# A state-space stage on one core: when ScalarE makes the decays of five states, and which states' products GpSimd makes

## The diff under test

Two lists are changed: `PAIRED` from (5,) to (10,), and `POOLED` from (2, 4, 7, 10, 12) to (2, 4, 6, 8, 12). And ACT makes some decays earlier: at n = 8, ahead of the Silu block, those of 8, 9 and 10; at n = 13, ahead of `softplus`, those of 13, 14 and 15. The copies c_kept stay where they were, so at 9, 10, 14 and 15 ACT does only these. The waits of each decay are the same formulas as before. The number of pooled states, of pairs and of table loads is unchanged.

```diff
-        PAIRED = (5,)
+        PAIRED = (10,)
-        POOLED = (2, 4, 7, 10, 12)
+        POOLED = (2, 4, 6, 8, 12)
...
+                begun = {9: (), 10: (), 14: (), 15: (), 8: (8, 9, 10), 13: (13, 14, 15)}
+                def decay(n, h):
+                    if n in POOLED:
+                        act.wait_ge(s["scan"], done + 2 * n - 1 + h)
+                    else:
+                        act.wait_ge(s["scan"], done + 2 * n - 7 + h if n >= 4 else done)
+                    dst = dbx[h] if n in POOLED else da[h][n % 4]
+                    act.activation(dst[:, :, 1:L + 1], two(dt[u][h][:, :]), ACT.Exp,
+                                   scale=a[:, h, n:n + 1]).then_inc(s["da"], 1)
+                def keep_c(n):
+                    act.wait_ge(s["c"], t * N_SPREAD + place_of_c(n) + 1)
+                    act.wait_ge(s["hc"], done + 2 * (n - 1) if n >= 2 else done)
+                    act.activation(c_kept[n % 2][:, :], c_all[:, 0:W2], ACT.Copy).then_inc(s["c_kept"], 1)
                 for n in range(DS):
-                    for h in HV:
...
+                    now = begun.get(n, (n,))
+                    if not now:
+                        keep_c(n)
+                    for m in now:
+                        decay(m, 0)
+                        if m == n:
+                            keep_c(n)
+                        decay(m, 1)
```

More of the change, by code:

```diff
@@ L913, in tile @@
                 act.wait_ge(s["dt"], 2 * (t + 1))
-                for n in range(DS):
-                    for h in HV:
[L916 to L927, removed]
+                begun = {9: (), 10: (), 14: (), 15: (), 8: (8, 9, 10), 13: (13, 14, 15)}
[11 more added lines that the diff above has]
+                    act.activation(c_kept[n % 2][:, :], c_all[:, 0:W2], ACT.Copy).then_inc(s["c_kept"], 1)
+                for n in range(DS):
+                    now = begun.get(n, (n,))
[6 more added lines that the diff above has]
+                        decay(m, 1)
                     if n + 2 in POOLED:
```

## The program it belongs to

```python
xact = silu(conv1d(x @ in_proj_x))            # 256 channels
dt = softplus(x_dbl[:, :8] @ dt_proj + b)
A = -exp(A_log)                               # 256 channels x 16 states
def step(h, t):
    dt_t, B_t, C_t, x_t = t
    h = h * exp(dt_t[:, :, None] * A) + (dt_t * x_t)[:, :, None] * B_t[:, None, :]
    return h, einsum('bds,bs->bd', h, C_t)    # sum over the 16 states
y = (ys + xact * D) * silu(z)
out = y @ out_proj
```

## The kernel as it stood

| what | value |
|---|---|
| median of 3 runs | 3041.76 us (3034.02 to 3046.06) |
| profiled execution: time | 3040.74 us |
| its span in the profile | 3039.0 us |
| the state-space tiles in the span | about 249 to 833 us |
| granted TensorE clock, mean | 0.882 of full speed |
| busy share of the span | PE 79%, DVE 68%, ACT 41%, POOL 25% |

### Profiler output for the unedited kernel

How to read it: one execution, slowest core, us unless ns; L and a number is a source line. 1 busy time by engine, 2 the same in 40 slices (tenths; PEclk the granted TensorE clock), 3 DMA queues, 4 the chain that set the end, 5 groups by cost and what they waited for, 6 DMA issues and landing times. The chain is left out here.

```text
span 3039.0 us, 44026 instructions
## 1 busy us (share of the span) xinstructions
PE 2402.0 (79%) x16426; PEld 1387.2 (46%) x16426; DVE 2068.4 (68%) x4427; ACT 1234.0 (41%) x1981; POOL 747.4 (25%) x712
## 2 busy tenths in 40 slices
PE   6747777778669999967888888687788888876598
PEld 2232222222234444335666666543466666665343
DVE  2256888888837777658888888613788888883332
ACT  3555555555432222343344443244334443431332
POOL 0005766676700000032222222101222222220000
PEclk9878998898879999988899999779789898986699
DMA  1000000000010000002222222100122222220000
GB/s 34 0 10 0 1 0 0 0 1 0 2 41 0 1 0 1 26 14 39 43 43 43 43 43 43 32 15 1 32 43 43 43 43 43 43 43 17 10 1 28
DMA packets 280818, 65.89 MB, mean 22 GB/s; under 512 B 272968, under 2 KB 274464, under 8 KB 280224
## 3 DMA queue, kind: packets, MB, share of 16 engines
q1 hardware_dynamic: 280608, 63.09, 11.2%
HBM read 44.20 MB, written 18.86 MB: 21 GB/s over the span
## 5 line engine op out<-in xcount | busy, mean ns | idle before, releaser
L949 POOL TENSOR_TENSOR ma_hc<-ma_state,ma_c 128x508 f32<-128x508 f32 x256 | 298.8, 1184 | 243.5 <-DVE ma_state L1048 144.3
L2133 DVE TENSOR_TENSOR fw_lane_x<-fw_lane_x,fw_lane_p 128x126 f32<-128x126 f32 (+22 forms) x992 | 326.8, 329 | 34.0
L2129 DVE TENSOR_TENSOR fw_lane_p<-fw_lane_a,fw_lane_x 128x126 f32<-128x126 f32 (+22 forms) x992 | 277.7, 280 | 29.6
L1712 PE MATMUL fw_p<-fw_w,fw_xs 128*127 128x512 f32 (+1 forms) x512 | 232.8, 589 | 54.0 <-DVE fw_qk L2113 26.3
L838 PE MATMUL ma_ps_y<-ma_hc,const 128*128 128x508 f32 x480 | 261.5, 672 | 16.4 <-POOL ma_hc L949 6.1
L1048 DVE TENSOR_TENSOR_SCAN ma_state<-ma_da,ma_ps_dbx 128x510 f32<-128x510 f32 x176 | 214.2, 1217 | 81.3 <-ACT ma_da L921 51.5
L1148 ACT ACTIVATE ex_sig<-ex_gate,ex_gate_scaled 128x508 f32<-128x508 f32 x128 | 87.6, 684 | 271.6 <-PE ex_gate L1118 271.6
L1674 POOL TENSOR_TENSOR fw_qk<-fw_qk,fw_masks 128x512 f32<-128x512 f32 x64 | 82.2, 1285 | 403.0 <-ACT fw_qk L1968 403.0
L838 PEld LDWEIGHTS ma_ps_y<-ma_hc,const 128*128 128x128 f32 x480 | 97.7, 213 | 154.3 <-issue 111.4
L1649 POOL MEMSET fw_k_rows<- 128x512 f32 x4 | 2.1, 525 | 659.1 <-POOLq L81 659.1
L1712 PEld LDWEIGHTS fw_p<-fw_w,fw_xs 128*127 128x127 f32 x512 | 91.4, 216 | 128.1 <-issue 118.8
(11 more groups left out here) (310 smaller groups left out, 5149.4 us busy)
## 6 DMA issues: line engine op xcount, KB each, us to landing
fw_lane_a<-fw_a_dram SPq DMA_DIRECT2D x64, 256.0 KB, 4.2
fw_a_dram<-fw_a_t SPq DMA_DIRECT2D x128, 64.0 KB, 2.1
fw_x_dram<-fw_lane_x SPq DMA_DIRECT2D x64, 128.0 KB, 2.9
fw_x_rows<-fw_x_dram SPq DMA_DIRECT2D x128, 64.0 KB, 3.2
fw_x_t<-fw_x_dram SPq DMA_DIRECT2D x128, 64.0 KB, 2.7
x_in<-in_x SPq DMA_DIRECT2D x4, 512.0 KB
ex_gate_up<-in_gate_up SPq DMA_DIRECT2D x1, 2048.0 KB
out<-h SPq DMA_DIRECT2D x1, 2032.0 KB, 6.2
```

The costliest lines, as they stand in the source:

```text
L949: pool.tensor_tensor(two(hc[m % 8][:, :]), state[m % 4][:, :, 1:L + 1], two(c_kept[n % 2][:, :]), ALU.mult).then_inc(s["hc"], 1)
L1712: pe.matmul(bank[0:C, bk, u * NH:u * NH + n] if name == "beta" else bank[0:C, bk, 0:n], xs[:, u * C:(u + 1) * C], w[:, at:at + n], start=T ...
L2129: dve.tensor_tensor(p, lane_a[:, j:j + 1, j + 1:BLOCK].to_broadcast(shape), lane_x[:, 0:shape[1], j:j + 1].to_broadcast(shape), ALU.mult)\
L2133: dve.tensor_tensor(below, below, p, ALU.subtract).then_inc(inverted[j], 1)
```

## Expected

DVE was taken to bound the stage, with two scans waiting for ACT's decays (51.5 and 24.3 us). 24.3 + 7 x 0.4 - 7 x 1.2 + 1.5 = 20.2 us, so 3040.7 - 20.2 = 3020.5; range 3003 to 3035 for 8 in 10.

## Timing with the edit

The kernel now needs 0.69% less time.

| what | before | after |
|---|---|---|
| median of 5 runs | 3041.76 us | 3020.82 us (3016.06 to 3026.47) |
| ratio, 95% interval | 1 | 0.9931 [0.9916, 0.9947] |
| span of the profiled execution | 3039.0 us | 3019.5 us |
| ahead of the stage (to the first `dtx`) | 247.27 us | 244.89 us |
| the eight tiles (first `dtx` to the last add of `h`) | 584.62 us | 566.48 us |

The change saves 21 us, 0.7%; 18.1 of the 19.5 us by which the profiled spans differ lie in the tiles. Ahead of them it is 2.4 less and behind them 1.0 more, in code that the change doesn't touch.

A forecast was written before the change was run, and what follows sets the result against it.

The forecast's parts named there:

- The second stall: DVE's wait at scan (14,0) for ACT's decay behind softplus goes whole: 24.3 us over 7 tiles.
- The first stall moves: DVE's 8.02 us wait at scan (9,0) mostly moves to waits at states 7 to 11; gain 0.4 a tile.
- The walk: Fourth tile replayed in the new order, each instruction at the later of its engine and semaphores; scan (11,0) at 440.24, not 440.63.
- both stalls go: Rival: decays are ready at 9 and 10, so both DVE waits vanish: 2965 us, chance 0.05.
- the front costs more: Rival: late decays of 8 or c_kept(8) start the Silu block 1 to 2 us later: 3031, chance 0.18.
- The split: At state 11 the pair's adds on POOL hold L507 and L509: 4.65 instead of 3.47, cost 1.2 a tile.
- the rival of the free split: Rival: the adds fall beside L503 or behind L509, so the 1.2 isn't paid: 3012, chance 0.18.
- PE's clock: Rival: PE's low clock lasts from z through y_adds(8) in every tile, 5.6 a tile, 39 us slower: 3060, chance 0.07.
- From 447.9 nothing on DVE waits: States 12 to 15, behind the split: decays of 14 and 15 are ready in time, so no new DVE wait.
- The sum: All terms over the stage: 24.3 + 7 x 0.4 - 7 x 1.2 + 1.5 = 20.2 us gained.
- The last tile: The b row of 9, held 2.31 us behind the pair's adds, is freed: gain 1.5 (0 to 2.5).

The follow-up runs named there:

- e1: Kernel before, old lists, with only the decays of 14 and 15 made ahead of softplus: 3023.33 us, 0.9940 of the kernel before.
- e3: Changed kernel with the pair one state later (PAIRED 11 instead of 10): 3020.64 us, 0.9935 of the kernel before.
- e9: Changed kernel with the pair at 12 (PAIRED 12 instead of 10) and nothing else: 3015.72 us, 0.9916 of the kernel before.
- e6: Changed kernel with PE's y_adds(7) ahead of the two z halves instead of behind them: 3032.39 us, 0.9968 of the kernel before.
- e7: Changed kernel with y_adds(7) ahead of z, and B and C matmuls, dt's rank and its copy each one state later: 3022.17 us, 0.9935.
- e5: Changed kernel once more, no edit, one execution for a second profile: 3026.36 us.
- e4: Changed kernel with the next tile's B and C matmuls, dt's rank and its copy each one state later: 3020.30 us, 0.9937 of the kernel before.
- e8: e7 with the pair at 12 (PAIRED 12 instead of 10): 3005.19 us, 0.9879 of the kernel before.

## Review

### Why the prediction was right, point by point

**The second stall.** It went whole, in all tiles, and no wait took its place at scan (14,0); its drive waits up to 0.28 in five tiles (below). e1 shows that this alone carries the gain.

**The first stall moves.** The walk ended with scan (11,0) 0.39 earlier than before. Measured from the tile's `dtx`, between tiles with z alike: 47.37 in the third tile of after (432.90 - 385.53), 47.74 in the second of before (365.82 - 318.08), both with fast z, 0.37; 48.95 in the fifth of after and 49.31 in the third of before, with z at 3.56 and 3.54, 0.36. The waits on the way were forecast as 0.5 and 0.4 at 7, 1.2 at 9, 4 at 10 and 1.1 at 11; the rows have 0.47, 0.38, 1.14, 2.20 (3.91 with slow z) and 1.11. The Silu block starts 0.35 later in the tile (420.97 - 385.53 against 426.41 - 391.32), forecast 0.33. So the rivals that both stalls go, and that the front costs more, are out.

**The split.** Forecast 4.65, measured 4.52 (440.39 - 435.87), against 3.47: 1.05 a tile and not 1.2. The adds at 437.16 run beside L507 and L509 in all seven tiles; the rival of the free split is out, and e3 shows what it would have given. The rule of the Trainium skill (SBUF — State Buffer, Who interferes with whom), by which a cast in a two-port mode and a VectorE instruction with two SBUF inputs contend with GpSimd, agrees: 0.42 and 0.68 with POOL idle (e9, third tile), 1.40 and 1.63 beside it.

**PE's clock.** Here the prediction had a rival, with the wrong place and sign. It feared that z, B, C and y_adds run at 1.2 GHz in every tile for 39 us. In the changed kernel just one of z and dt's first half ran at 1.2 GHz in each of the seven tiles, z in two and dt's half in five; before, z did in five tiles and dt's first half in none (in the seventh dt's second half took 1.79 instead of 1.11, and scan (14,0) stood 4.03). That gave 2.9 us at z (19.95 before, 17.06 after, all seven) and took 3.6 behind the split (the last column of the table). There dt's half and y_adds(11) are slow, the b row of 14 comes 0.28 late, and softplus later too; c_kept(14) stands behind softplus, so that hc(14) and hc(15) run on POOL from 451.39 to 455.95 beside L1006, which takes 1.74. "From 447.9 nothing on DVE waits" was the step that failed, and the hold of L1006 was not looked for, though the prediction had hc(15,1) end at 462.5, just when DVE asks for dt's sums, with no margin. In the two tiles where dt's half is fast, nothing waits there and L1006 takes 1.28, as forecast.

**The sum, mended.** Take the clock out: each gain, plus z after less z before, plus the last column, is 2.2, 2.5, 2.5, 2.7, 2.6, 2.5, 3.2, mean 2.61; the prediction's 24.3 / 7 + 0.4 - 1.2 is 2.67. 7 x 2.61 + 2.9 - 3.6 = 17.6, and the last tile 0.55 make the 18.1 of the stage; this last line adds up by the way the terms were taken out, and the test is 2.61 against 2.67.

**The last tile.** Forecast 1.5, measured 0.55. The step that failed: the hold of the b row of 9 behind the pair's adds does not go but follows the pair, to the b row of 14. In both kernels the y_adds between the pair's adds and the held row took 3.6 to 3.7 and not 1.87, so a part of either hold is PE's clock.

```profile
795.52 0.69 DVE L1053 TENSOR_TENSOR ma_ps_dbx<-ma_ps_b,ma_dtx 128x508 f32<-128x508 f32 x1 [1.50 <-PE ma_ps_b L816]
```

**The total.** The stage gained 18.1 where the sum had 20.2. That the forecast of 3020.5 and the median of 3020.82 agree so well owes 1.4 us to the parts ahead of and behind the stage, which the change doesn't touch, and more to chance: the runs spread over 10 us.

### What to carry to other kernels

A decay made ahead of a long block on ScalarE pays nearly in full (20.8 of 24.3 us in e1) where the next thing that VectorE needs is ready anyway, and hardly where another engine's order is a little less late: walk each stall to its second cause before its microseconds are booked. When work is moved on GpSimd, look at what VectorE runs at its new time, not only at who waits for it. And where TensorE stands about 2 us several times a period, look where its slow stretch falls before and after the edit; keeping TensorE fed in one such place (e6) gained nothing alone, and with the next limit lifted too (e7) the slow stretch fell on another instruction in four of seven tiles.

### What the runs showed of the hardware

- Where TensorE ran at 1.2 GHz at z and at dt's first half was the same in two executions of the same kernel (e5). It was not one place a tile in every kernel: of these two, one is slow in each tile of the changed kernel, both in six of seven tiles of e4, neither in e8. Behind a stand of 1.9 us z was fast in five tiles and slow in two of the changed kernel, and slow in all of e4; behind one of 0.18 it was fast in all (e6 to e8). Behind a stand of 2.38 the y_adds(8) were fast in three tiles and slow in four of e7. Whether a stand is followed by the low level can't be read off its length alone.
- Code behind the stage that no edit touched took 2205 to 2219 us in the profiled executions of these kernels (2205.3 in e4, 2218.6 in e6). The three highest are the three builds with y_adds(7) ahead of z (e6 2218.6, e7 2216.2, e8 2216.4); the nine others lie at 2205.3 to 2211.5. With one profile of each build, then, some 8 us go with that edit and the rest is spread. This is as large as most of the edits here, so that a gain in a stage has to be read in the stage, and the total given beside it. The cause is open.
